# Eight PSUM banks in place of four for the attention product of a fused layer

## The diff under test

`emit_smm` writes its eight groups into eight banks, each into its own, where it went twice around banks 0 to 3.

```diff
@@ def emit_smm(feats_done):
             need(t, cS, feats_done)
             need(t, cS, wstate["wt_done"])
             for oc in range(8):
-                bk = oc % 4
+                bk = oc
                 guard_bank(bk)
                 for rc in range(8):
                     ii = t.matmul(p[bk][:, :], Wt_sb[:, rc, oc * 128:(oc + 1) * 128],
```

## What the kernel has to compute

```python
xn = _layernorm(x)
# attention with random features
ab, AB = xis, exp(xis)
rfs(z)  = 1/sqrt(1024) * AB * exp(z @ (ab[:, None] * proj).T - 0.5 * |z|^2 * ab^2)
weights = rfs(input_weights)                # (1024 outputs, 1024 features)
feats   = rfs(xn)                           # (tokens, 1024 features)
s = einsum('bsr,or->bso', feats, weights)   # the product that the change touches
# feed-forward net, hidden width 4096, ternary weights with a scale per output
h = silu(lin(xn, w1)) * lin(xn, w2)
h = gelu(lin(h, h1))
h = gelu(lin(h, h2))
g = silu(lin(h, w3))
return x + s * g
```

## Baseline

| | before |
|---|---|
| time, median of 3 runs | 2795.33 us |
| profiled execution, its own time | 2793.58 us |
| its span on the slowest core (core 7) | 2792.0 us |
| TensorE matmul busy | 2636.5 us (94%) |
| VectorE busy | 251.3 us (9%) |
| ScalarE busy | 354.5 us (13%) |
| matmuls of the changed product | 256, 62.2 us busy |
| TensorE idle in front of them | 36.5 us |

### Its profile

One profiled execution on the slowest core, in us unless ns is written; L12 is line 12 of the kernel. 1 busy time (PEld: TensorE's weight loads), 2 busy tenths in 40 slices (PEclk: granted clock), 3 DMA queues, 4 the chain that ended last, 5 costly groups with the idle time before them and its releaser, 6 DMA issues.

```text
span 2792.0 us, 28223 instructions; the slowest of 8 cores (2785.0 to 2792.0 us)
## 1 busy us (share of the span) xinstructions
PE 2636.5 (94%) x12054; PEld 1184.4 (42%) x12054; DVE 251.3 (9%) x382; ACT 354.5 (13%) x493; POOL 205.3 (7%) x391
## 2 busy tenths in 40 slices
PE   2799999999889999999998999999997999999996
PEld 0344444444334444444443444444443444444443
DVE  2133000000022300000002310000002210000001
ACT  0211010101201101011111200101010110101010
POOL 1010000000010000000001000000000000000000
PEclk9899999999999999999999999999998999999998
DMA  9078888888669888888767887778856798888883
GB/s 158 10 121 138 154 153 152 153 153 153 106 134 168 143 153 153 153 153 151 136 112 143 152 154 153 153 152 153 153 109 149 133 160 152 155 154 153 151 152 90
DMA packets 67115, 396.25 MB, mean 142 GB/s; under 512 B 7328, under 2 KB 11696, under 8 KB 21936
## 3 DMA queue, kind: packets, MB, share of 16 engines
q0 software_dynamic: 57408, 377.51, 76.3%
q1 hardware_dynamic: 9584, 16.92, 2.1%
HBM read 763.51 MB, written 8.39 MB: 276 GB/s over the span
## 4 chain that ended last, share of the span: by engine, by line
PE 94%; DMA 2%; DVE 2%; ACT 1%; SPq 1%; issue 1%; DVEq 0%; POOL 0%; ACTq 0%
PE pb L483 63%; PE pb L527 8%; PE pb L400 8%; PE pb L423 8%; PE pb L356 2%; PE pb L373 1%; DMA xt_sweep<-xT 1%; PE pb L332 1%; DMA xt_r<-xT 1%; ACT t L540 0%; DVE s_sb L547 0%; PE pb L242 0%; SPq L562 0%; PE pb L244 0%; ACT h_sb L494 0%
## 5 line engine op out<-in xcount | busy, mean ns | idle before, releaser
L483 PE MATMUL pb<-h_sb,wring 128*128 128x512 bf16 x4096 | 884.7, 379 | 0.0
L483 PE MATMUL pb<-g_sb,wring 128*128 128x512 bf16 x4096 | 884.7, 379 | 0.0
L483 PEld LDWEIGHTS pb<-h_sb,wring 128*128 128x128 bf16 x4096 | 400.5, 98 | 484.8 <-issue 2.3
L483 PEld LDWEIGHTS pb<-g_sb,wring 128*128 128x128 bf16 x4096 | 400.8, 98 | 483.3
L527 PE MATMUL pb<-h_sb,wring 128*128 128x512 bf16 x1024 | 232.7, 391 | 18.8 <-ACT t L540 18.8
L423 PE MATMUL pb<-xn_fm,wring 128*128 128x512 bf16 x1024 | 231.5, 379 | 0.3 <-DMA wring<-w2p 0.3
L400 PE MATMUL pb<-xn_fm,wring 128*128 128x512 bf16 x1024 | 231.5, 379 | 0.0
L547 DVE TENSOR_TENSOR s_sb<-t,s_sb 128x512 f32<-128x512 bf16 x32 | 22.1, 692 | 2026.9 <-ACT t L540 2024.1
L494 ACT ACTIVATE h_sb<-pb,h2s_c 128x512 bf16<-128x512 f32 x128 | 88.0, 687 | 795.8 <-PE pb L483 786.9
L494 ACT ACTIVATE g_sb<-pb,h1s_c 128x512 bf16<-128x512 f32 x128 | 88.0, 687 | 692.9 <-PE pb L483 683.7
L527 PEld LDWEIGHTS pb<-h_sb,wring 128*128 128x128 bf16 x1024 | 102.2, 100 | 148.7 <-issue 34.6
(11 more groups left out here) (71 smaller groups left out, 397.8 us busy)
## 6 DMA issues: line engine op xcount, KB each, us to landing
wring<-h1p POOLq DMA_DIRECT2D x128, 1024.0 KB, 9.3
wring<-h2p POOLq DMA_DIRECT2D x128, 1024.0 KB, 9.0
wring<-w1p POOLq DMA_DIRECT2D x32, 1024.0 KB, 13.2
wring<-w2p POOLq DMA_DIRECT2D x32, 1024.0 KB, 10.5
wring<-w3p POOLq DMA_DIRECT2D x32, 1024.0 KB, 8.9
xt_r<-xT SPq DMA_DIRECT2D x32, 256.0 KB, 6.6
y<-s_sb SPq DMA_DIRECT2D x32, 256.0 KB, 5.8
xt_sweep<-xT POOLq DMA_DIRECT2D x32, 128.0 KB, 13.8
```

What stands on the lines that cost most here:

```text
L483: ii = t.matmul(p[quad[og]][:, :], wring[:, slot, k8, og * 128:(og + 1) * 128], src_sb[:, kk * 8 + k8, :], start=(kk == 0 and k8 == 0), st ...
```

## Forecast, written ahead of the run

TensorE, busy for 94% of the span, was taken as the bound, so only its idle time could be gained. Three boundaries at 6.1 us less 3.0 for restarts gave about 15 us off: 2779 us, range 2772 to 2787.

## Measured

The edit saved 0.69% of the run time.

The kernel after takes 2774.87 us (median of 10 runs), the kernel before 2794.23 us (median of 10 runs): 19.36 us less, a ratio of 0.9931 with a 95% interval of 0.992 to 0.9942. The profiled execution of after took 2776.31 us with a span of 2774.7 us on its slowest core, core 2.

What follows compares the result with a forecast made beforehand.

Steps and rivals of the forecast that it cites:

- the copies stand on VectorE behind the residual adds: Second token block, product's fifth group: waits for the first copy, queued behind residual adds that run from 808.31 to 809.0.
- The wait moves and does not end: Gate strip after the product: needs banks 0 and 1, so waits for two copies, some 5 to 8 us long.
- The mis-sized term: the restart: Matmuls after each boundary's stall: 3.1 us lost to slow running, so up to 3.0 us more over three boundaries.
- restarts no dearer than before: Alternative for the three block boundaries: without extra restart loss the gain is 18 us, not about 15.
- The first block: Product in the first block: no wait to hide, 13.81 us for 64 matmuls, gives nothing.
- the danger named: Last four copies wait for output stores, delaying gate-strip VectorE work 7 us more per boundary than saved: about 2816 us.

## Review

### Why the prediction was right

**The main cause.** The change takes nothing away and makes nothing faster; it lets 32 more matmuls of the product, 6.9 us at full speed, run at each of the three block boundaries while TensorE would otherwise wait for a copy. On the eight cores TensorE's idle time for these copies fell from 34.4 to 16.8 us in the mean, 17.6 of the 19.36 us (2794.23 to 2774.87) that were gained. That this is the cause was shown in three ways. With six banks, so that two groups move and not four, the kernel took 2782.35 us against 2793.1 us, 10.75 us less, for 10.4 us of matmuls moved. With the product put behind the next block's first two strips, where it never waits, four and eight banks both took 1.0014 of the time before: the banks bring nothing by themselves. And with the residual loads issued early the wait in front of the product became shorter with four banks (2773.76 us against 2793.74) and all but vanished with eight (2749.67 us).

**What ends the wait.** The forecast said that the copies stand on VectorE behind the residual adds. That held: in the kernel after, the first copy starts 0.10 us after the last add has ended (809.01 + 0.69 to 809.80), and the adds in turn wait 29.1 us in all on core 7 for residual tiles that are loaded only when a buffer comes free. With these loads issued before the last layer, the copies came 4.9 us earlier. The Trainium skill, on the page "TensorE: Matmul & The Clock Gate" (section "Architectural detail: the array is 16× 32×32, not 1× 128×128"), calls the queues of VectorE and ScalarE strictly first in, first out. The trace agrees: the copies, whose sums had long been in their banks, ran only after the last add.

**The wait moves and does not end.** It was forecast that the next strip, whose first results need banks 0 and 1, would stall in the product's place, for 5 to 8 us, until the second copy is done, one copy (0.8 us) later than the product had to wait. On core 7 it stalled 5.96, 7.32 and 5.22 us, in each case until the second copy.

**The mis-sized term: the restart.** A restart is what the matmuls right after a stall lose by running slower. The forecast took 3.0 us off for restarts that would each cost 3.1 us, as behind a stall of 4.71 us elsewhere in the block. They cost 1.76, 2.54 and 2.10 us on core 7, 6.4 in all against 6.3 before. On the six cores whose traces lack no matmul records (1 to 5 and 7) the three restarts cost 6.4 us in the mean against 7.1 before, so nothing had to be taken off. The 18 us that the forecast gave for restarts no dearer than before was nearer the measured 19.36 us. Of the 4 us by which 2779 us was too long, the restarts are some 3; the rest is that the kernel before measured 2794.23 us and not the 2795.33 us that the forecast started from. The granted clock (1.00 is 2.4 GHz) shows why there is a restart in both kernels. Core 7 of the kernel before, then of the kernel after, at the second block: stretch, its length, busy time and count of PE, PEld, DVE, ACT and POOL, granted clock, DMA share, GB/s.

```profile
799.00:800.00 1.00, 0.00 (x0) 0.00 (x0) 0.00 (x0) 0.00 (x0) 0.00 (x0) 1.00 1.00 172
801.00:802.00 1.00, 0.00 (x0) 0.00 (x0) 0.00 (x0) 0.00 (x0) 0.00 (x0) 0.50 0.87 270
808.00:809.00 1.00, 0.00 (x0) 0.00 (x0) 0.90 (x2) 0.00 (x0) 0.00 (x0) 0.50 0.64 234
813.00:814.00 1.00, 1.00 (x4) 0.38 (x3) 0.65 (x1) 0.00 (x0) 0.00 (x0) 0.50 0.77 154
815.00:816.00 1.00, 1.00 (x7) 0.42 (x5) 0.48 (x1) 0.00 (x0) 0.00 (x0) 1.00 0.92 354
```

```profile
806.00:807.00 1.00, 0.00 (x0) 0.00 (x0) 0.38 (x1) 0.00 (x0) 0.00 (x0) 1.00 0.96 371
808.00:809.00 1.00, 0.00 (x0) 0.00 (x0) 0.37 (x1) 0.00 (x0) 0.00 (x0) 0.50 0.82 307
810.00:811.00 1.00, 0.00 (x0) 0.00 (x0) 0.90 (x2) 0.00 (x0) 0.00 (x0) 0.50 0.56 143
813.00:814.00 1.00, 1.00 (x4) 0.34 (x3) 0.90 (x2) 0.00 (x0) 0.00 (x0) 0.50 0.66 98
815.00:816.00 1.00, 1.00 (x6) 0.47 (x5) 0.90 (x2) 0.00 (x0) 0.00 (x0) 1.00 0.98 371
```

Before, TensorE stood still from 798.15 to 809.15 us, and the clock was at 0.50 (the lower level, 1.2 GHz) from 801 us on. After, it stood still from 805.48 to 811.44 us, and the clock was at 0.50 from 808 us on. In both kernels the matmuls therefore began at the lower clock, which was back at 1.00 by 815 us: the shorter stall is still long enough for the clock to fall before TensorE resumes. The same page of the Trainium skill, in "Part 1: The HAM clock gate", says that the count of slow matmuls at a kernel's start varies from run to run and should not be fitted. Restarts behind a stall vary in the same way in the two traces: on core 7 the six cost 1.47 to 2.67 us, and the longest stall (13.40 us) had the cheapest.

**The first block and the danger named.** The product of the first block, which never waited, took 13.81 us before and after, as forecast. The way to end slower, copies of the last four groups held back by output stores, did not come about: the eight copies ran without a gap, and VectorE then waited 4.29 us for TensorE.

**What stays open.** On the six cores with complete traces the spans are 19.0 us shorter in the mean (2789.5 and 2770.5 us). Of that, 17.7 us are TensorE's idle time for the copies and 0.8 us the cheaper restarts; the last half microsecond was not traced.

### What to carry to other kernels

Where an engine waits for another to empty a buffer, count the work that could run before it needs that buffer. Here more banks brought about that work's time and no more, and the rest of the wait went to the next taker. Look there for what ends it; here it was residual loads issued too late, and with these early and eight banks together the kernel took 2749.67 us. Before moving work out of a wait, ask what the wait held back: with the product placed later, weight loads went on, the residual adds ended later, and the slowest core gained nothing.

### What was not expected

An idle TensorE seems to have helped the transfers; no run tried this by itself. With the product placed behind two strips of the next block, so that it no longer stalled TensorE, the residual reloads took 11.3 us from issue to landing in the median of core 5 and not 6.3, and the stall came back in another place, 40.5 us over three boundaries against 32.8 us on that core before. The second surprise was the restart: on core 7 a stall of 5.22 us cost as much restart as one of 12.06 us, 2.10 and 2.14 us.
